# Logits between output projection and key products, and other places for the split of the hidden layer, the token places and the sends

**Profiler page.** One profiled execution on the slowest core, in us unless ns is written; L12 is line 12 of the kernel. 1 busy time (PEld: TensorE's weight loads), 2 busy tenths in 40 slices (PEclk: granted clock), 3 DMA queues, 4 the chain that ended last, 5 costly groups with the idle time before them and its releaser, 6 DMA issues.

```text
span 2103.5 us, 39915 instructions
## 1 busy us (share of the span) xinstructions
PE 1949.1 (93%) x14653; PEld 1535.8 (73%) x14653; DVE 1456.3 (69%) x2787; ACT 1426.4 (68%) x2170; POOL 1001.4 (48%) x1195
## 2 busy tenths in 40 slices
PE   6999999999999999999999999999999983999998
PEld 5676767676767676777767776767777752999998
DVE  4787777677777767677777777777777666565565
ACT  6878686868686868677777777777777751444444
POOL 3444545454545454535454545353545353444444
PEclk9999999999999999999999999999999996999999
DMA  3000101010101010101010101000000024764664
GB/s 131 4 18 11 41 11 42 1 51 1 51 1 48 4 41 11 41 11 41 11 41 11 41 11 41 11 31 21 23 30 12 31 71 136 221 189 134 194 179 141
DMA packets 74652, 112.52 MB, mean 53 GB/s; under 512 B 10713, under 2 KB 53214, under 8 KB 74464
## 3 DMA queue, kind: packets, MB, share of 16 engines
q1 hardware_dynamic: 59456, 67.88, 11.3%
q0 software_dynamic: 15008, 42.10, 5.4%
HBM read 63.09 MB, written 48.65 MB: 53 GB/s over the span
## 4 chain that ended last, share of the span: by engine, by line
PE 76%; ACT 10%; DVE 9%; issue 2%; DMA 1%; another core or an unknown queue 0%; POOL 0%; SPq 0%; POOLq 0%; DVEq 0%; ACTq 0%
PE bank_o L1227 10%; PE ring L1206 7%; PE ring L1211 6%; PE ring L1185 6%; PE ring L1133 5%; PE ring L1134 5%; PE ring L1139 5%; ACT prob L596 4%; ACT prob L590 4%; PE acc L1250 3%; PE ring L1192 3%; PE acc L1252 3%; PE acc L1258 3%; DVE q_lo L795 2%; DVE kT L790 2%
## 5 line engine op out<-in xcount | busy, mean ns | idle before, releaser
L514 POOL TENSOR_SCALAR_AFFINE_SELECT prob<-prob 128x256 f32<-128x256 f32 x512 | 211.5, 433 | 633.5 <-ACT prob L596 629.1
L590 ACT ACTIVATE prob<-ring 128x1024 f32<-128x1024 f32 (+1 forms) x384 | 330.0, 879 | 212.5 <-PE ring L1211 189.3
L790 DVE TENSOR_TENSOR kT<-ring,kT 64x512 fp32r<-64x512 f32 x256 | 176.4, 689 | 311.7 <-ACT kT L603 309.8
L596 ACT ACTIVATE prob<-prob 128x1024 f32<-128x1024 f32 (+1 forms) x384 | 342.7, 915 | 5.3
L526 POOL TENSOR_TENSOR key_sum<-prob 128x768 f32<-128x768 f32 x128 | 237.5, 1855 | 196.1 <-PE bank_d L1241 182.0
L1206 PE MATMUL ring<-qT,kT 128*128 128x256 f32 (+3 forms) x1024 | 248.0, 345 | 70.7 <-DVE totals_of L904 27.0
L1227 PE MATMUL bank_o<-prob,v 128*32 128x512 f32 (+3 forms) x4096 | 305.2, 439 | 8.4 <-issue 5.5
L1206 PEld LDWEIGHTS ring<-qT,kT 128*128 128x128 f32 x1024 | 172.2, 195 | 155.7 <-issue 70.5
L806 DVE RECIPROCAL norm<-bank_d 128x512 f32<-128x512 f32 x64 | 214.9, 3358 | 40.9 <-PE bank_d L1241 33.5
L1227 PEld LDWEIGHTS bank_o<-prob,v 128*32 128x32 f32 x4096 | 115.4, 110 | 173.0 <-issue 160.8
L1211 PE MATMUL ring<-q_lo,kT 128*128 128x256 f32 (+3 forms) x1024 | 236.9, 335 | 0.0
(11 more groups left out here) (218 smaller groups left out, 4589.1 us busy)
## 6 DMA issues: line engine op xcount, KB each, us to landing
xin<-first SPq DMA_DIRECT2D x71, 257.0 KB
xin<-second SPq DMA_DIRECT2D x71, 129.0 KB
xin<-base SPq DMA_DIRECT2D x71, 128.0 KB
x_next<-in_x SPq DMA_DIRECT2D x16, 512.0 KB, 4.6
x_res<-in_x SPq DMA_DIRECT2D x16, 512.0 KB, 3.8
raw_e<-in_w SPq DMA_DIRECT2D x4, 1024.0 KB, 7.4
first<-pad SPq DMA_DIRECT2D x9, 257.0 KB, 7.0
second<-pad SPq DMA_DIRECT2D x9, 129.0 KB, 6.8
```

The source lines that it names most:

```text
L514: last = nc.gpsimd.affine_select(out=diag, in_=diag, compare_op=ALU.is_ge, fill=0.0, base=0, pattern=[[0, 2], [1, P]], channel_multiplier=-1)
L590: nc.scalar.activation(probs[p % PROBS][u][:, :, :], slot[:, :, 0:UNIT_COLS[u]], ACT.Tanh, scale=SCALE / SOFTCLAMP).then_inc(act_emptied, 1)
L596: nc.scalar.activation(cols, cols, ACT.Exp, scale=SOFTCLAMP).then_inc(exp_done, 1)
L790: last = nc.vector.tensor_tensor(kT[head_rows[1 - h], h, :], slot[r, 1, :], kT[r, h, :].bitcast(F32), ALU.subtract)
```

**Old kernel.**

| what | before |
|---|---|
| median of 3 runs | 2111.32 us (2110.22 to 2123.47) |
| the profiled execution's own time | 2105.32 us |
| its span | 2103.5 us |
| TensorE busy (PE) | 1949.1 us, 93% |
| VectorE busy (DVE) | 1456.3 us, 69% |
| ScalarE busy (ACT) | 1426.4 us, 68% |
| GpSimd busy (POOL) | 1001.4 us, 48% |
| mean granted TensorE clock | 0.971 of full speed |

**Reference program.**

```python
x = x + attention(layernorm(x))       # 16 heads of 64, sim = 50 * tanh(q.k / 8 / 50), causal softmax
t = layernorm(x)
shared = gelu(t @ sw1 + sb1) @ sw2 + sb2
probs = softmax(t @ gate_w + gate_b)  # 8 experts
topk_p, topk_i = top_k(probs, 2)
h = gelu(einsum('td,edf->etf', t, w1) + b1)
y = einsum('etf,efd->etd', h, w2) + b2
out = x + shared + combine(topk_p, topk_i, y)
```

**Patch.**

- The turning of the logits moves from the end of pair 3 to pair 4, between the output projection and the query and key products. Their emptying, their exponential and the choice of the experts move accordingly; the choice now comes behind the remainders of keys and queries.
- The split of the shared network's hidden layer (`split_hidden`) moves from pair 5 to pair 6, and the placing of the tokens (`place_tokens`) from pair 6 to the end of pair 7.
- GpSimd sends to `second` in pair 0 of the sequence after next (before: in pair 7 of the next), and to `first` in pair 1 of the sequence after next (before: in pair 0).
- In the first sequence two of the four value projections move from pair 1 to pair 0, the value weights are split by GpSimd, not by ScalarE and VectorE, the other splits come in other pairs, and the norm of the second sequence is made in pair 1, not in pair 3.

```diff
--- before.py
+++ after.py
@@ -85,6 +85,8 @@
     for i in range(NSEQ):
         for p in range(PAIRS):
             units += scores(i, p)
+            if i >= 1 and p in EARLY_UNITS:
+                units += [(EARLY_UNITS[p], i - 1, 0, 0)]
             if p + 1 < PAIRS:
                 units += [("qk", i, p + 1, 0)]
             elif i + 1 < NSEQ:
@@ -93,8 +95,7 @@
                 units += [(kind, i - 1, 0, 0) for kind in FFN_UNITS[p]]
             if i + 1 < NSEQ and p == 6:
                 units += [("turn1", i + 1, 0, 0)]
-            if p in V_UNITS:
-                units += [("v", i, t, 0) for t in V_UNITS[p]]
+            units += [("v", i, t, 0) for t in v_units(i, p)]
             if i >= 1 and p in LATE_UNITS:
                 units += [(LATE_UNITS[p], i - 1, 0, 0)]
     units += [(kind, NSEQ - 1, 0, 0) for kind in LAST_UNITS]
@@ -102,10 +103,19 @@
 
 
 UNIT_ORDER = (2, 0, 1)
-V_UNITS = {1: (0, 1, 2, 3)}
+
+
+def v_units(i, p):
+
+    if i == 0:
+        return {0: (0, 1), 1: (2, 3)}.get(p, ())
+    return range(NT) if p == 1 else ()
+
+
 
 FFN_UNITS = {2: ("turn2",), 3: ("gate",), 4: ("hidden",), 7: ("out",)}
-LATE_UNITS = {3: "logits", 5: "pos"}
+EARLY_UNITS = {4: "logits"}
+LATE_UNITS = {5: "pos"}
 LAST_UNITS = ["turn2", "gate", "logits", "hidden", "pos", "out"]
 RING = ring_plan()
 AT = {unit: n for n, unit in enumerate(RING)}
@@ -246,6 +256,7 @@
         small_loaded = sem("small_loaded")
         hi_split = sem("hi_split")
         lo_split = sem("lo_split")
+        v_split = sem("v_split")
         const_ready = sem("const_ready")
         const2_ready = sem("const2_ready")
         xnext_loaded = sem("xnext_loaded")
@@ -325,7 +336,7 @@
             cols("w_2", 0, FC * D, rows(w2s)),
         ]
         loaded = [sem(f"loaded{k}") for k in range(len(loads))]
-        parts = [("w_k", 0), ("w_q", 1), ("w_v", 2), ("w_o", 3), ("w_1", 5), ("w_2", 6)]
+        parts = [("w_k", 0), ("w_q", 1), ("w_o", 3), ("w_1", 5), ("w_2", 6)]
 
         x_tiles = x.rearrange("s (t p) d -> s p t d", p=P)
         out_rows = out.rearrange("s n d -> (s n) d")
@@ -336,7 +347,7 @@
 
         TILE = tile_list()
 
-        LATER_SPLIT = {0: 2, 2: 3, 3: 4, 4: 5}
+        LATER_SPLIT = {2: 2, 3: 3, 4: 4}
         SLOT_STEPS = NT + 5
 
         block = ctx.enter_context(nc.Block())
@@ -532,15 +543,23 @@
                 nc.gpsimd.tensor_tensor(sums[:, :, 2 * P:], sums[:, :, 2 * P:],
                                         t13[:, :, N - P:], ALU.add).then_inc(sum_steps, 1)
 
+
+            pool.wait_ge(loaded[2], 16)
+            nc.gpsimd.tensor_copy(split["w_v"][0][:, :], raw["w_v"][:, :]).then_inc(v_split, 1)
+            pool.wait_ge(v_split, 1)
+            nc.gpsimd.tensor_tensor(split["w_v"][1][:, :], raw["w_v"][:, :], split["w_v"][0][:, :].bitcast(F32),
+                                    ALU.subtract).then_inc(v_split, 1)
             pool.wait_ge(const_ready, 2)
+            pool.wait_ge(v_split, 2)
             for i in range(NSEQ):
                 for p in range(PAIRS):
                     mask(i, p)
                     sum_keys(i, p)
                     if p == 0 and i >= 2:
+                        send_second(i - 2)
+                    if p == 1 and i >= 2:
                         send_first(i - 2)
-                    if p == 7 and i >= 1:
-                        send_second(i - 1)
+            send_second(NSEQ - 2)
             send_first(NSEQ - 2)
             pool.wait_ge(projected, NSEQ * PAIRS)
             clear_pad()
@@ -645,13 +664,14 @@
                 for p in range(PAIRS):
                     clamp(i, p, 2)
                     exponentiate(i, p, 2)
-                    if i >= 1 and p == 4:
-                        exp_gate(i - 1)
                     clamp(i, p, 0)
                     clamp(i, p, 1)
                     exponentiate(i, p, 0)
                     if p >= 3:
                         exponentiate(i, p, 1)
+
+                    if i >= 1 and p == 4:
+                        exp_gate(i - 1)
 
                     def meanwhile():
                         if p == 2 and i >= 1:
@@ -667,11 +687,10 @@
                         exponentiate(i, p, 1)
                     if i == 0 and p in LATER_SPLIT:
                         split_hi(LATER_SPLIT[p])
-                    if p in V_UNITS:
-                        if i >= 1:
-                            act.wait_ge(valued, i * PAIRS)
-                        for t in V_UNITS[p]:
-                            copy_v(i, t)
+                    if p == 1 and i >= 1:
+                        act.wait_ge(valued, i * PAIRS)
+                    for t in v_units(i, p):
+                        copy_v(i, t)
                     if i >= 1 and p == 4:
                         hidden_gelu(i - 1)
 
@@ -783,13 +802,16 @@
                 nc.vector.tensor_tensor(x2T[1][:, :, :], slot[:, :, :], x2T[0][:, :, :].bitcast(F32),
                                         ALU.subtract).then_inc(dve_emptied, 1)
 
-            def empty_qk(i, p):
+            def empty_k(i, p):
                 slot, done = ring[AT["qk", i, p, 0] % 2], 3 * (i * PAIRS + p)
                 dve.wait_ge(qk_hi, done + 1)
                 for h, r in enumerate(head_rows):
                     last = nc.vector.tensor_tensor(kT[head_rows[1 - h], h, :], slot[r, 1, :],
                                                    kT[r, h, :].bitcast(F32), ALU.subtract)
                 last.then_inc(k_lo, 1)
+
+            def empty_q(i, p):
+                slot, done = ring[AT["qk", i, p, 0] % 2], 3 * (i * PAIRS + p)
                 dve.wait_ge(qk_hi, done + 2)
                 for h, r in enumerate(head_rows):
                     last = nc.vector.tensor_tensor(q_lo[r, h, :], slot[r, 0, :], qT[r, h, :].bitcast(F32),
@@ -952,7 +974,8 @@
             for k in range(2):
                 split_lo_part(k, slice(0, P)).then_inc(lo_first, 1)
             empty_turned1(0)
-            empty_qk(0, 0)
+            empty_k(0, 0)
+            empty_q(0, 0)
             for k in range(2):
                 split_lo_part(k, slice(P, HD)).then_inc(lo_split, 1)
             dve.wait_ge(small_loaded, 16 * 3)
@@ -981,8 +1004,6 @@
                         chunk = None
                     if p == 2 and 1 <= i < NSEQ - 1:
                         end_next(i + 1)
-                    if p == 4 and i >= 1:
-                        empty_logits(i - 1)
                     if p == 6 and i >= 1:
                         empty_pos(i - 1)
                     if i == 0 and p == 3:
@@ -992,30 +1013,32 @@
                     if p == 1 and i >= 1:
                         split_values(*chunk)
                     if p == 4 and i >= 1:
-                        choose(i - 1)
-                    if p == 5 and i >= 1:
+                        empty_logits(i - 1)
+                    if p == 6 and i >= 1:
                         split_hidden(i - 1)
-                    if p == 6 and i >= 1:
-                        place_tokens(i - 1)
-                    if p + 1 < PAIRS:
-                        empty_qk(i, p + 1)
-                    elif i + 1 < NSEQ:
-                        empty_qk(i + 1, 0)
+                    following = (i, p + 1) if p + 1 < PAIRS else (i + 1, 0)
+                    if following[0] < NSEQ:
+                        empty_k(*following)
+                        empty_q(*following)
                     if p == 2 and i >= 1:
                         empty_turned2(i - 1)
                     if p == 3 and i >= 1:
                         empty_gate(i - 1)
+                    if p == 4 and i >= 1:
+                        choose(i - 1)
                     if p == 6 and i + 1 < NSEQ:
                         empty_turned1(i + 1)
                     if p == 7 and i >= 1:
                         add_shared(i - 1)
                     if chunk is not None and p != 1:
                         split_values(*chunk)
+                    if p == 7 and i >= 1:
+                        place_tokens(i - 1)
+                    if i == 0 and p == 1:
+                        begin_next(1)
+                        end_next(1)
                     if i == 0 and p in LATER_SPLIT:
                         split_lo(LATER_SPLIT[p])
-                    if i == 0 and p == 3:
-                        begin_next(1)
-                        end_next(1)
                     if p == 1 and i >= 1:
                         weigh_values(i - 1, PAIRS - 1)
                         if i + 1 < NSEQ:
@@ -1317,7 +1340,7 @@
             pe.wait_ge(xn_hi, 1)
             project_qk(0, 0, (lo_first, 1), (lo_first, 2))
             MIDDLE = {2: turn2, 3: gate, 4: hidden, 7: shared_out}
-            LATE = {3: turn_logits, 5: count_earlier}
+            LATE = {5: count_earlier}
             for i in range(NSEQ):
                 for p in range(PAIRS):
                     for u in UNIT_ORDER:
@@ -1326,6 +1349,8 @@
                         project_out(i, p - 4)
                     elif i >= 1 and p < 2:
```

(21 more changed lines are left out.)

**Effect.** The edit saved 0.68% of the run time.

The kernel after takes 2096.45 us (median of 31 runs, 2091.76 to 2101.74), the kernel before 2110.39 us in as many runs beside it (2095.58 to 2126.63): ratio 0.9932, 95% interval 0.9916 to 0.9948. It is 14 us faster. The forecast was 2121 us.

What follows compares the result with a forecast made beforehand. TensorE (93% busy) was taken to bound the kernel from the second sequence to the last attention pair; +14 to +28 us over 14 sequences and about -8 us at the start gave 2121 us, range 2088 to 2146.

Steps and rivals of the forecast that it cites:

- 0.2 us of transposes: Behind pair 4's later start, transposes were to add 0.2 us, making about +1 us a sequence.
- The wait of the residual add: Pair 1's later sends to the first table slip the residual add 5.5 us; 2.6 us come through to pair 3's scores.
- Moving the splits and places within VectorE's order should cost nothing: Moving splits and places in VectorE's order was to cost nothing, those pairs being long on TensorE.
- The logits: Border of pairs 3 and 4: moving logits behind the output projection removes two waits, about 1.8 us a sequence with transposes.
- The start: First sequence: value products fill 2.83 us idle, ScalarE loses a 1.9 us split; with the second sequence about -8 us.
- The clock: Border of pairs 3 and 4, granted clock 0.87: up to 1.7 us may return; a slower clock sometimes makes +2 a sequence.

**Why the prediction was wrong.**

Forecast were 2121 us, slower by some 10 us; measured were 2096.45 us against 2110.39 (ratio 0.9932, interval 0.9916 to 0.9948). The time lies in the range, on the other side of no change, and that it lies in it is luck: a gain and a loss, each larger than forecast, nearly cancel. In a sequence the forecast had 1.8 us of waits gone, 2.6 us of new wait and 0.2 us of transposes, +1.0 us (up to +2 with a slower clock); the runs show 4.4 us gained and 4.6 us lost, +0.2. Over the whole kernel the forecast had 14 to 28 us lost in 14 sequences and 8 gained at the start. The two traces have 3.0 us lost in 13 sequences, 10.2 gained by the end of the second sequence and 2.5 behind the last mark.

**The main cause.** The measured 14 us are the difference of two much larger amounts. The kernel after with nothing but its sends put back where they had been took 2035.81 us (ratio 0.9643), so all the other parts together are worth 3.6% of the time, some 75 us. Placing the sends to the first table in pair 1 takes about 60 of them back. With the two batches exchanged, so that the sends to the second table stand in pair 1 and those to the first in pair 0, the kernel took 2034.92 us, so it is the residual add's wait for the first table, and not the sends as such, that costs. A sequence is 106.9 us before, 102.5 us without the bad wait, 107.2 us after.

**The wait of the residual add: right in kind, too small.** The prediction had the sends end near 791 us in the old trace's time and land by 793, a slip of 5.5 us in VectorE's queue, of which 2.6 us reach TensorE. In the kernel after VectorE waits 7.42 us for the sends, where it waited 1.13 us for TensorE before. It goes on 2.7 us after the row of the last send ends; the forecast had 2 us. TensorE waits 3.6 us (1.45 for the rows, 1.60 for the query remainder, 0.52 for the turned tokens), not 2.6. Between the kernels with the batches as in the change and exchanged, the sequence differs by 4.6 us: 3.5 us of idle TensorE and 1.1 us of longer busy time.

**The step that failed: "Moving the splits and places within VectorE's order should cost nothing: those pairs are long on TensorE".** The forecast set the term to zero because TensorE would hide VectorE's work there, and it is what decides the gain. Alone, moving the split of the hidden layer to pair 6 and the placing of the tokens to the end of pair 7 brought 2078.53 us (ratio 0.9862), 2.1 us a sequence; behind the moved logits the two bring 6.5 us a sequence (109.1 to 102.5, the latter with the start of the change and the sends as before). Two waits of TensorE in the old profile showed that it did not hide this work: 1.8 us for the token totals (`totals_of`) in pair 6, which the run with the two moves alone took down to 1.3, and 0.9 to 1.6 us at the start of pair 0, which it took away. VectorE's slack in pair 5 was 2.6 us: 2.21 before the reciprocal and 0.42 before the key remainder of pair 6.

**The logits: the two waits went, the sum did not follow.** The prediction took 1.8 us a sequence for the waits for gateT and the logits, wherever VectorE's work went. Moved alone, the logits made the kernel slower: 2132.82 us, ratio 1.0097. Both waits had gone, but the choice of the experts now stood later in VectorE's order, and with the split of the hidden layer behind it VectorE reached the remainders of pair 6 so late that TensorE waited 3.3 us for them, 45.9 us in all. In the sequence looked at TensorE then ran for 4 us at the lower of its two clock levels (granted clock 0.50); of the 2.1 us that a sequence lost, 1.3 are longer busy time. With the split of the hidden layer in pair 6 as well the kernel took 2063.90 us (ratio 0.9795): the one move turns +2.1 us a sequence into -2.7. The parts don't add; the logits cost 2.1 us a sequence or gain, by whether the split is out of pair 5.

**A wait that the sum left out.** At the start of pair 0 TensorE waited 0.9 to 1.6 us in 13 of the sequences before, 14.6 us in all, mostly released by nothing that the profile names. In the kernels that place the tokens at the end of pair 7 it does not appear; in that with the logits and the split moved, which places them in pair 6, it does (12.2 us). Moving the placing as well is worth another 1.7 us a sequence (104.2 to 102.5, the latter with the sends as before). What makes ScalarE late there was not found. One trait is common to the four kernels that have the wait: GpSimd sends to the second table just before those scores, and in each of the 54 cases TensorE goes on 4.2 to 5.0 us after the first of the four sends starts. Where the placing is later, those sends go out behind ScalarE's first scores, or stand in another pair. No run moved these sends alone, so whether they or the placing itself bring the wait stays open.

**The start: about right.** The forecast had about 8 us for the start and the second sequence, which has no sends to wait for; the traces show 6.8 us by the end of the first sequence and 3.4 us more in the second. The 2.83 and 1.9 us that it named for the first are less than the 6.8 measured there, and the same first sequence differed by up to 2.7 us between traces. The parts of the first sequence alone gave 2106.99 us, ratio 0.9965 (0.9928 to 1.0002), and in their trace the same 6.8 us, but nothing more in the second sequence (102.88 us against 102.90). With the logits and the split of the hidden layer moved that sequence takes 99.59 us, so its gain is theirs.

**The clock.** The forecast named up to 1.7 us of clock that a sequence might get back, and in its sum up to 1 us that it might lose. In the window from 195 to 1595 us the granted clock was 0.97 with the logits alone, 0.99 before and after, 1.00 with the batches exchanged. Rows of the columns PE, PEld, DVE, ACT and POOL busy (with instruction counts), granted clock, DMA share and GB/s, first for the kernel after:

```profile
195.00:1595.00 1400.00, 1324.61 (x9905) 989.97 (x9902) 1032.88 (x1893) 1033.40 (x1413) 691.64 (x834) 0.99 0.08 26
```

then for the kernel after with the batches exchanged:

```profile
195.00:1595.00 1400.00, 1369.31 (x10328) 1027.22 (x10327) 1077.77 (x1967) 1074.15 (x1471) 718.48 (x875) 1.00 0.08 27
```

TensorE is idle for 75.4 us of the 1400 in the first and 30.7 in the second, which is 5.8 and 2.2 us a sequence; its busy time is 101.4 and 100.3 us. So of the 4.6 us three quarters are waits, and a quarter is longer busy time for the same work, beside the lower clock. Against the kernel before (5.4 idle, 101.5 busy), the kernel with the sends exchanged gains 3.2 us in waits and 1.2 in busy time: more waits than the 1.8 us of the forecast, and a clock inside its 1.7.

**What to carry to other kernels.**

When an operation is moved within the order of an engine, look at each later place of that order for its slack, and not at the wait that the move removes: here a piece of 3.1 us was moved, the next pair had 2.6 us of slack, two later subtractions now took 3.0 us more, beside GpSimd's sums, and a 3.3 us wait came up at the end of that pair. Add up the idle moments of the engine between the new place and the wait, not only the last one. A change that joins several moves must be run part by part in the body that repeats; this one hid 60 us of loss in a gain of 75, and exchanging two lines leaves the kernel at 2034.92 us. For a send whose source is overwritten, place it by what waits for its landing first: of two batches in the same two places, the one whose buffer is needed soonest goes first. A wait can cost more than its length: look at TensorE's busy time behind it as well.

**What was not expected of the hardware.**

- After four indirect sends of GpSimd, issued at 1.28 us distance, the engine that waits for them went on 2.70 us after the last one's row ended.
- Some orders of the same work scatter more than others: the kernel before took 2095.58 to 2126.63 us in 31 runs and the one with the new first sequence alone 2088.56 to 2115.88 in 12, against 2091.76 to 2101.74 in 31 for the kernel after and 2129.49 to 2137.10 in 10 for the slowest, with the logits alone. Three runs of the kernel before were 2104.40 us at a mean granted clock of 0.972, 2113.77 at 0.971 and 2127.97 at 0.964, so the slower runs have the lower clock.
- The subtraction of the hidden layer's split, the same instruction, took 1.31 us in the kernel before and 2.73 us where GpSimd's key sums ran over it, in each of 14 sequences; with GpSimd idle over it, it took 1.22 us.
- In pair 0 of the kernel before ScalarE began the first unit of scores at 760.06 us though TensorE had ended it at 758.19, and VectorE's weighting was late by 1.56 us at the same time, while GpSimd issued sends. With the sends in pair 7 but the placing moved, so that they go out after those scores, this is not seen. The cause stays open.
